# A new order of steps in a six-phase transformer kernel: zero products and weight turns at other places

## The edit

Only the list of steps is replaced. The steps with a result are the same ones; the pairs of zero products go from 15 to 18. In sa0 there are now three `hot` up to `v0`, in place of two; `ck0` stands before the second `o0` and no more behind the last; `v0` 0 comes ahead of all three `km`, and `v0` 1 after the third `a0`. From the `ln` of ca0 to the end of ff0 two `hot` remain, one ahead of that `ln` and one ahead of an `up` of ca0, where there were four; weight turn 0 moves from between the two `T` of ca0 to behind `pvc0`, turn 1 from before ff0's `ln` to between ca0's `o0` and `oT`, turn 2 from sa1 (behind `g1`) to between ff0's two `up`, ahead of `w1`. One `hot` is new ahead of sa1's `g1`. In layer 1's cross attention four pairs stand around `nm` of ca1, ahead of its `T`, and three more up to `pvc1`; in ff1 there are four pairs, one of them behind `T`, where there were four with two behind `T`.

```diff
 ORDER = """
-pre: hot sa0: ln ln nm nm pre: hot sa0: T T pre: bs sa0: k0 q0 km v0 km km b0 c0 v0 a0 a0 a0 a0 b0 pv0 b0 c0 a0 a0 a0
-a0 o0 c0 a0 a0 a0 a0 b0 pv0 c0 a0 a0 a0 a0 o0 pv0 pv0 o0 pre: hot sa0: o0 ca0: ln pre: ck0 sa0: oT pre: hot sa0: oT
-ca0: ln nm sa0: wo0 wo0 pre: ck1 ca0: nm T pre: wt ca0: T q0c q0c up b2 pre: cv1 ca0: c2 a2 a2 a2 a2 pvc0 pvc0 o0 o0
-pre: hot ca0: up pre: wt ff0: ln ln ca0: oT pre: hot ca0: oT wo0 ff0: nm ca0: wo0 pre: vw ff0: nm T pre: hot ff0: T w1
-w1 w1 up up sa1: ln ff0: w1 w2 sa1: ln nm nm pre: g1 wt sa1: T pre: wt sa1: T q1 v1 k1 k1 b1 b1 up k1 q1 v1 nr1 v1 k1
-t1 nr1 b1 pv1 b1 t1 v1 wo1 nr1 t1 nr1 pv1 t1 pv1 pv1 wo1 ca1: ln nm up sa1: wo1 wo1 ca1: T s1 s1 s1 nr s1 nr pre: hot
-hot ca1: nr pT pre: hot ca1: pvc1 pT pre: hot ca1: pT pT nr pvc1 ff1: ln ca1: pvc1 pvc1 pre: hot hot ff1: nm T pre:
-hot hot ff1: up wp wp wp wp w2
+sa0: ln pre: hot sa0: ln nm nm T T pre: hot bs sa0: k0 q0 pre: hot sa0: v0 km km km b0 c0 a0 a0 a0 v0 a0 b0 pv0 b0 c0
+a0 o0 a0 a0 a0 c0 a0 a0 a0 a0 b0 pv0 c0 a0 a0 a0 a0 pre: ck0 sa0: o0 pv0 pv0 o0 pre: hot sa0: o0 pre: hot ca0: ln sa0:
+oT oT wo0 wo0 ca0: ln nm pre: ck1 ca0: nm T up T q0c pre: hot ca0: up q0c b2 pre: cv1 ca0: c2 a2 a2 a2 a2 pvc0 pvc0
+pre: wt ca0: o0 o0 pre: wt ca0: oT ff0: ln ca0: oT ff0: ln ca0: wo0 wo0 ff0: nm nm pre: vw ff0: T T up pre: wt ff0: up
+w1 sa1: ln ff0: w1 w1 w1 w2 pre: hot sa1: ln pre: g1 sa1: nm nm T pre: wt sa1: T v1 q1 up k1 k1 b1 b1 q1 v1 k1 nr1 nr1
+v1 k1 t1 b1 pv1 b1 t1 v1 wo1 nr1 t1 nr1 pv1 t1 pv1 pv1 wo1 ca1: ln sa1: wo1 wo1 pre: hot hot ca1: nm pre: hot hot ca1:
+T up s1 s1 s1 pre: hot ca1: nr s1 pT pre: hot ca1: nr pre: hot ca1: nr nr pvc1 pT pT pT ff1: ln ca1: pvc1 pvc1 pvc1
+pre: hot hot ff1: nm pre: hot ff1: T pre: hot ff1: wp up wp wp wp w2
 """
```

## What the kernel has to compute

```python
# layer 0
h = layernorm(x, ln1_g, ln1_b)
x = x + mha(h, h, sa_wq, ..., sa_wo, sa_bo)            # 16 heads x 8
h = layernorm(x, ln2_g, ln2_b)
x = x + mha(h, context, ca_wq, ..., ca_wo, ca_bo)      # 64 keys
h = layernorm(x, ln3_g, ln3_b)
x = x + gelu(h @ mlp_w1.T + mlp_b1) @ mlp_w2.T + mlp_b2
# layer 1
x = attn(ln(x, g1, b1), ln(x, g1, b1), Wq1, Wk1, Wv1, Wo1, bo1) + x   # 16 heads x 64
x = attn(ln(x, g2, b2), context, Wq2, Wk2, Wv2, Wo2, bo2) + x
a, gate = split(ln(x, g3, b3) @ Wp + bp)
x = a * gelu(gate) @ Wf + bf + x
```

## The kernel as it stood

| | before |
|---|---|
| time, median of 3 runs | 101.78 us (101.77 to 101.85) |
| profiled execution, its own time | 102.52 us |
| its span on the slowest core (core 0) | 100.7 us |
| spans of the other seven cores | 98.5 to 99.3 us |
| busy on core 0: PE, PEld | 86.9, 68.6 us |
| busy on core 0: DVE, ACT, POOL | 51.4, 53.2, 14.0 us |
| chain that ended last, by engine | PE 62%, DVE 10%, ACT 8%, DMA 7%, issue 6% |
| `hot` products (L550) | x30, 6.3 us busy |
| mean granted clock of cores 0 to 7 | 0.983, 1.000, 0.983, 0.999, 0.983, 0.983, 1.000, 0.983 |

### One profiled run, no edit

How to read it: one execution, slowest core, us unless ns; L and a number is a source line. 1 busy time by engine, 2 the same in 40 slices (tenths; PEclk the granted TensorE clock), 3 DMA queues, 4 the chain that set the end, 5 groups by cost and what they waited for, 6 DMA issues and landing times.

```text
span 100.7 us, 2037 instructions; the slowest of 8 cores (98.5 to 100.7 us)
## 1 busy us (share of the span) xinstructions
PE 86.9 (86%) x747; PEld 68.6 (68%) x747; DVE 51.4 (51%) x152; ACT 53.2 (53%) x134; POOL 14.0 (14%) x32
## 2 busy tenths in 40 slices
PE   4984899899999988997989999999999964688590
PEld 3752675577647857856969977768678853577590
DVE  5672725951813554504850661886695024982351
ACT  5004345178274271492949454499799610748050
POOL 4310060000001711800300400000000001150200
PEclk9999759999999999999999999999999999999999
DMA  1745699999930000000000000000000000000000
GB/s 51 52 57 133 192 303 346 303 334 366 346 149 0 0 3 0 10 0 0 0 0 7 0 0 0 0 0 0 7 0 0 0 0 0 7 0 0 0 0 26
DMA packets 5896, 6.78 MB, mean 67 GB/s; under 512 B 4640, under 2 KB 5248, under 8 KB 5504
## 3 DMA queue, kind: packets, MB, share of 16 engines
q1 hardware_dynamic: 3824, 6.60, 21.5%
q10 hardware_dynamic: 2064, 0.07, 1.1%
HBM read 6.60 MB, written 0.07 MB: 66 GB/s over the span
## 4 chain that ended last, share of the span: by engine, by line
PE 62%; DVE 10%; ACT 8%; DMA 7%; issue 6%; POOL 2%; SPq 1%; POOLq 1%; ACTq 0%
DMA wv<-wa_in 7%; PE bank L407 5%; PE bank L610 4%; PE bank L417 4%; PE bank L633 4%; PE bank L479 4%; PE bank L593 4%; PE bank L621 3%; PE bank L566 3%; PE bank L601 3%; DVE mx L867 2%; PE bank L396 2%; ACT probs L707 2%; ACT probs L704 2%; PE bank L429 2%
## 5 line engine op out<-in xcount | busy, mean ns | idle before, releaser
L867 DVE TENSOR_REDUCE mx<-bank 128x2 fp32r<-128x512 f32 x16 | 9.9, 685 | 8.5 <-PE bank L396 8.5
L971 POOL TENSOR_TENSOR rstd<-ve,minus_half 128x1 f32<-128x1 f32 x10 | 5.5, 556 | 44.2 <-DVE ve L841 44.0
L704 ACT ACTIVATE probs<-bank 128x512 f32<-128x512 f32 x16 | 8.3, 602 | 4.2 <-PE bank L417 4.1
L785 ACT ACTIVATE pr<-bank,mx 128x256 f32<-128x256 f32 x16 | 7.4, 486 | 2.8 <-DVE mx L935 2.8
L837 DVE BATCH_NORM_STATS2 stats<-bank 128x6 f32<-128x128 f32 x8 | 2.4, 295 | 12.5 <-PE bank L645 5.0
L550 PE MATMUL bank<-blank 128*128 128x256 f32 x30 | 6.3, 312 | 0.0
L407 PE MATMUL bank<-qd,km 32*128 32x256 f32 x64 | 5.5, 462 | 0.7 <-DVE mx L867 0.4
L679 ACT ACT_TABLE_LOAD x4 | 5.1, 1283 | 1.3 <-PEq L1057 1.3
L364 PE MATMUL bank<-ident,z 128*128 128x128 f32 x10 | 2.9, 298 | 3.3 <-DVE z L854 3.3
L825 DVE RECIPROCAL rden<-bank 128x8 f32<-128x8 f32 (+1 forms) x6 | 1.3, 223 | 8.6 <-PE bank L453 8.5
L935 DVE TENSOR_REDUCE mx<-bank 128x2 f32<-128x512 f32 x8 | 5.1, 685 | 1.2 <-PE bank L610 1.2
(11 more groups left out here) (145 smaller groups left out, 190.9 us busy)
## 6 DMA issues: line engine op xcount, KB each, us to landing
wd<-wd_in SPq DMA_DIRECT2D x1, 1792.0 KB, 20.7
kv<-kv_in SPq DMA_DIRECT2D x1, 1536.0 KB, 13.1
wc<-wc_in SPq DMA_DIRECT2D x1, 1536.0 KB, 18.1
wb<-wb_in SPq DMA_DIRECT2D x1, 704.0 KB, 9.3
rows<-rows_in SPq DMA_DIRECT2D x1, 384.0 KB, 6.9
x<-x_in SPq DMA_DIRECT2D x1, 128.0 KB, 2.6
kv<-kv_in SPq DMA_DIRECT2D x1, 96.0 KB, 3.6
wqd<-wa_in ACTq DMA_DIRECT2D x1, 64.0 KB, 4.0
```

Of the source, the lines that this page charges most:

```text
L704: act.activation(probs[:, slot_of[(*step, 0)], :], ps[:], ACT.Exp, scale=SCALE0).then_inc(done, 1)
L785: ins = act.activation(pr1[:, i % 3, 2 * n + g, :], ps[:, n * TOK:(n + 1) * TOK], ACT.Exp, bias=mx1[:, head:head + 1], accum_out=sum1[:, h ...
L867: dve.tensor_reduce(mx0[:, :, 4 * g + i], ps[:].rearrange("p (q k) -> p q k", q=QT), AX_X, ALU.max, negate=True).then_inc(done, 1)
L971: pool.tensor_tensor(rstd[:, i:i + 1], ve[:, i:i + 1], minus_half[:], ALU.pow).then_inc(rstd_set, 1)
```

## On the chip

Faster: a run takes 1.7% less time than it did.

| | before | after |
|---|---|---|
| time, median | 101.78 us (101.77 to 101.85) | 100.09 us (99.94 to 100.21) |
| ratio after to before | | 0.9831, 95% interval 0.9814 to 0.9848 |
| profiled execution, its own time | 102.52 us | 99.94 us |
| its span on the slowest core | 100.7 us (core 0) | 98.1 us (core 4) |
| spans of the other cores | 98.5 to 99.3 us | 97.4 to 97.9 us |

A forecast was written before the change was run, and what follows sets the result against it. TensorE was taken as dense nearly everywhere on the chain that ended last, so steps moved into gaps save their whole length. Four moves sum to 1.4 us, less 0.2 us loss: 100.6 us, from 99.8 to 101.6.

The forecast's parts named there:

- the 0.72 of core 5 from 82 to 88 us: Around ca1: new zero pairs may lift core 5's granted clock, 0.72 on average; booked as nothing.
- Turn 0 out of the chain: In ca0: ScalarE's copy, between those of ck1 and the queries, goes behind pvc0 where both engines wait; 0.60 us gain.
- ck0 ahead of the second o0: End of sa0: ck0's three ScalarE copies no longer hold up the first turned output, ready 0.35 us sooner; 0.35 us gain.
- Two zero pairs out of ca0: Around turn 1: two pairs of 0.24 us each go, VectorE's normalisation keeps one busy waiting; 0.25 us gain.
- Turn 2 out of sa1: Ahead of sa1's transposes: 0.44 us moves into a wait of ff0, a new 0.24 us zero pair replaces it; 0.20 us gain.
- v0 (sa0's values, a product that waits for the weights `wv`) ahead of all three km: In sa0: a late v0 holds all three km, 0.57 us each, the third freeing c0's bank; 0.2 us loss.
- The feared half clock in layer 0: Fewer zero pairs in ca0 and ff0, longer c0 wait: half clock earlier, 102.3 us; chance of slower overall 0.11.

The follow-up runs named there:

- the new start alone: Kernel before with only sa0's new start: one zero pair ahead of v0, v0 ahead of all km, one pair behind the transposes; 101.75 us, ratio 1.0024.
- the moved steps alone: Kernel before with ck0, weight turn 0 and turn 2 moved as in the change, all 15 zero pairs kept; 106.27, 100.95, 105.61 and 105.44 us.

## Review

### Why the forecast hit the time and missed half of its reasons

The forecast was 100.6 us, a gain of 1.2 us; measured were 100.09 us, a gain of 1.69 us. The time lies in the range and the direction is right, but some two fifths of the gain came from a cause that had been priced at nothing, and that the sum still came out near is luck.

**What the measured gain is made of.** With only the steps up to sa1 in their new order the kernel takes 100.73 us, with only those from ca1 on 100.91 us, with neither 101.67 us (median beside them), with both 100.09 us. The new order up to sa1 is thus worth 0.8 to 0.9 us (by the stages of the two traces 0.86 us), the new order from ca1 on 0.6 to 0.8 us. The main cause of the first is that ck0 (two products of the context, with three copies by ScalarE) and weight turn 0 (four transposes of a quarter of layer 1's weights, with a copy by ScalarE) left the chain: put back into the changed kernel they make it 101.09 us. The second is the clock: TensorE idled 1.81 us while ca1's layer norm ran elsewhere, and the granted clock then fell to the half, 1.2 GHz, on 4 of 8 cores before and on 3 of 8 in each of three kernels that keep the gap (the new order up to sa1 with the old one behind it, the new start alone, the moved steps alone). With four pairs of zero products in that gap it fell on none of 32 cores in four kernels, and these four pairs added to the kernel before, with nothing else changed, gave 100.95 us beside a median of 101.80 us, as much as the whole new tail. The timed executions say the same: 148 of 336 cores of the kernel before have a mean clock of 0.983 or less, as a fall of 3.4 us makes it, and none of 264 cores with the gap filled. In the stage behind the transpose VectorE's reductions wait for products of `s1`; at half clock it took up to 0.94 us more.

A part of the 1.69 us is the luck of the draw. The kernel before has two groups of times, about 101.0 and 101.8 us, by whether a core with a fallen clock ends last, and its four executions in the comparison all lie in the slower one. Against the mean of 42 further executions, 101.51 us, the change gained 1.4 us.

The Trainium skill, "TensorE: Matmul & The Clock Gate", section "Part 1: The HAM clock gate", says that the array's clock gate knows two states, 1.2 and 2.4 GHz, that the slow one is the default and activity of the array releases it, and that the moment at which it changes is not tied to the kernel's start, so that it varies from run to run. This case agrees: 0.50 is the lowest value in any stretch, and the same program falls on some cores and not on others.

**The step that failed.** The forecast saw the 0.72 of core 5 from 82 to 88 us and booked nothing, "core 5 still ended at 98.8 us, as core 6 did with a full clock". Equal spans are no equal work. VectorE's first sums and the last copy, core 5 of the kernel before first:

```profile
3.38 0.29 DVE L837 BATCH_NORM_STATS2 stats<-x 128x6 f32<-128x128 f32 x1 [0.72 <-DMA x<-x_in]
...
96.52 0.29 DVE L890 COPY x<-bank 128x128 f32<-128x128 f32 x1 [0.58 <-PE bank L566]
```

and core 6:

```profile
3.84 0.29 DVE L837 BATCH_NORM_STATS2 stats<-x 128x6 f32<-128x128 f32 x1 [1.18 <-DMA x<-x_in]
...
96.57 0.29 DVE L890 COPY x<-bank 128x128 f32<-128x128 f32 x1 [0.58 <-PE bank L566]
```

From data to result core 5 took 93.14 us and core 6 92.73 us: 0.41 us lost, 0.34 of it in the two stages behind ca1's transpose, and hidden by an input that came 0.46 us sooner. Since the metric is the slowest core, it is the one on which a fall and a late input meet that counts: in one run of 101.76 us a core with the half clock ended 0.8 us behind all others, and in all 25 slower ones of 42 executions of the kernel before the longest core had a mean clock of 0.983 or less.

**The terms of the sum.**

- Turn 0 out of the chain, between kb (the copies of ck1) and the copy of the queries: forecast 0.60 us, measured 0.49 us (4.98 to 4.50 from `wo0` to `b2`). Right; the copy of the queries that follows overlapped less.
- ck0 ahead of the second o0: forecast 0.35 us, measured 0.30 us for the whole stage from c0 to `wo0`, 0.25 with the zero pairs as before. Right. Put back together, these two cost 1.0 us, of which 0.24 us is a zero pair that VectorE's normalisation hides once ck0 is out of the way.
- Two zero pairs out of ca0: forecast 0.25 us, measured nothing; the stage from `b2` to `vw` is 10.75 us in both. The chain after, on core 4, shows VectorE in their place:

```profile
43.68 0.37 PE bank L453 x2
...
44.07 0.27 DVE rden L825
...
44.36 0.29 DVE on L828
...
44.85 0.30 DVE on L828
...
45.20 0.33 PE bank L459
```

The pairs had stood on the chain only as its filling: they ran while VectorE normalised, and a chain that names TensorE does not say that TensorE set the pace. The turn that now precedes `o0` (L575) costs nothing there either: `o0` starts 8.04 us after `b2` in both kernels, and with the turn moved and all pairs kept the stage is 10.76 us.

- Turn 2 out of sa1, with a zero pair in its place: forecast 0.20 us, measured 0.10 us (0.34 less from g1 on, 0.24 more ahead of it). Moved with no pair in its place it gave the same 0.10 us, because sa1's layer norm is the limit; the pair is free.
- v0 (sa0's values, a product that waits for the weights `wv`) ahead of all three km copies of sa0's keys: forecast a loss of 0.2 us, measured 0.04 us where `wv` is early and up to 0.27 us where it is late, in a later run with this start up to 0.7 us (c0 4.76 us behind the first `h`, in place of 4.04). The new start alone left the time as it was, ratio 1.0024 [0.9988, 1.0059].
- The feared half clock in layer 0, priced at 102.3 us (the numbers beside it, 100.6 and 1.9 us, make 102.5), did not come in the changed kernel. Its model was core 0 of the kernel before, from 11 to 15 us, 1.4 us longer from c0 to `wo0`. That execution took 102.52 us, the timed ones 101.78 us: it is no part of the gain. But it can come. With ck0 and turns 0 and 2 moved and all zero pairs kept, three of four executions took 105.4 to 106.3 us, each with one core at a mean clock of 0.934, in the one traced at half clock from 36 to 50 us; and with ck0 and turn 0 put back, one execution of ten took 102.58 us with one core at 0.983. What keeps the changed kernel free of this stays open.

So the moves were overrated (1.4 less 0.2 us forecast, 0.86 us by the stages) and the clock was left out (0 forecast, 0.6 to 0.8 us measured). The two errors have opposite signs, which brought the forecast to 0.5 us from the measured time.

### What to carry to other kernels

Before pricing a zero product or any filler, ask what the next engine is doing meanwhile: one that covers another engine's wait costs nothing and gives nothing when it is removed, though the chain names it. Where TensorE waits through a layer norm, look at the granted clock behind the gap on every core, in short stretches; a few zero products in the gap cost nothing and here saved 0.6 to 0.8 us. Where a time comes in two groups, take many executions of both kernels before subtracting medians. Compare cores from the arrival of their data and by stages, not by their spans.

### What the runs showed of the hardware

- An idle time of 1.81 us, one transpose, and 0.49 us more of idle time were followed by half clock on 13 of 32 cores in four kernels; with the first idle time cut to 0.86 us, on none of 32. Products of zeros kept the clock up.
- A fall needs no such gap: with the moved steps alone one core was at half clock for 13.6 us from 36.2 us on (an estimate from stretches of 2 us) with two idle times of 0.56 and 0.33 us in the 6 us ahead, and the stage took 16.47 us in place of 10.75.
- A fall costs by its phase: from `s1` to the first difference 1.79 to 2.54 us in place of 1.60, from core to core of the same program.
- VectorE could start on the input `x` (128 KB) at 2.93 to 3.89 us, from core to core and between executions, a spread larger than most of the terms above.
- On cores 1 and 3 of the kernel before the first transpose waited for two zero pairs that took 1.05 us, over twice the 0.24 us of a pair later on, while the clock's row shows 1.00: 3.72 and 3.22 us from data to `h` in place of 2.78. With one pair fewer ahead of the transpose it was at most 3.15 us after and 3.41 us in the other traces with that start; with the start alone in its new order the time did not move.
